# Attention rows interleaved over 16 partitions, three QT buffers, K in two zeroed halves

## The diff under test

The row order becomes lane c of every group of eight partitions (`c::LANES`), 16 partitions for each product of parts, with the heads in two halves of 64 partitions. `QT` is half as long and has three buffers. `KD` receives the K rows, and a new VectorE stage, `by_half`, multiplies it by a row mask into `KZ`, which holds K once with either half zeroed. Maxima are found in blocks of 64 queries (a row of the tile is one query and one of two heads), with keys 64 to 256 long, in 22 units. For batch 0 the maxima go back in two stages of four head pairs each. The loads for later stages are issued in batch 1, the first q rows of batch 0 by ScalarE's queue, and the positions of the order are new.

```diff
-        KT = [sb(f"KT{i}", [P, NKV, T], BF16) for i in range(2)]
+        KD = [sb(f"KD{i}", [P, GG, T], BF16) for i in range(2)]
+        KZ = [sb(f"KZ{i}", [P, HALVES, GG, T], BF16) for i in range(KBUF)]
...
-            QT = [attention.enter_context(nc.sbuf_tensor(f"QT{i}", [P, NH, T], BF16)) for i in range(2)]
+            QT = [attention.enter_context(nc.sbuf_tensor(f"QT{i}", [P, HP, 2 * T], BF16)) for i in range(KBUF)]
...
+                for part in range(3):
+                    sp.wait_ge(k_parts[part], b + 1)
+                    for c in (c for c, combo in enumerate(COMBOS) if combo[1] == part):
+                        sp.dma_start(kd[c::LANES, :, :], part_k[b % 2][64:, part, :]).then_inc(k_rows[b % 2], 16)
+                if b < KBUF:
+                    sp.wait_ge(init_qt[b], 1)
+                else:
+                    sp.wait_ge(st_done, SU * (b - KBUF + 1))
...
+                        if (b, part) not in ROWS_BY_ACT:
+                            sp.dma_start(qt[c::LANES, :, :], part_q[b % 2][:, part, :]).then_inc(q_rows[b % KBUF], 16)
+                if b + 2 < B:
+                    load_xT(b + 2)
-                if b == 0:
+                if b == 1:
+                    for a in range(B):
+                        load_ctxT(a)
                     for c in range(2):
                         load(w_in[:, c], w_ffn[c], ld_w[c])
                     load(x_s[:], x_tok, ld["x"])
...
+                pe.matmul(o[:, :, QB * i:], identb[:], later, start=True, stop=False, skip_group_check=True)
+                for j in range(per):
+                    p = p0 + j
+                    last = pe.matmul(o[:, HALVES * j:HALVES * (j + 1), :], qt[:, p, P * i:P * (i + 1)],
+                                     kz[:, :, p // 2, 0:keys], start=False, stop=True, skip_group_check=True)
...
-                pe.matmul(ST[n % 2][:, :], KT[i][:, g, kc * P:(kc + 1) * P],
-                          QT[i][:, REP * g:REP * (g + 1), q * P:(q + 1) * P], start=True, stop=True).then_inc(st_done, 1)
+                pe.matmul(ST[n % 2][:, :], KZ[b % KBUF][:, a, g, kc * P:(kc + 1) * P],
+                          QT[b % KBUF][:, 2 * g:2 * g + 2, q * 2 * P:(q + 1) * 2 * P], start=True, stop=True).then_inc(st_done, 1)
...
+STAGES = [[(0, 4), (4, 8)], [(0, 8)], [(0, 8)], [(0, 8)]]
...
+            def by_half(b, u):
+
+                v.wait_ge(mask_rows, 1)
+                v.wait_ge(k_rows[b % 2], ROWS * (b // 2 + 1))
+                if b >= KBUF:
+                    v.wait_ge(st_done, SU * (b - KBUF + 1))
+                for a in range(HALVES):
+                    last = ve.tensor_scalar(KZ[b % KBUF][:, a], KD[b % 2][:, :, :], rowmask[:, a:a + 1], None, ALU.mult)
+                    if a == 0:
+                        step(last)
+                last.then_inc(kz_done, 1)
```

More of the change, by code:

```diff
@@ L24 @@
 F32R = mybir.dt.float32r
+I32 = mybir.dt.int32
 BF16 = mybir.dt.bfloat16
@@ L49 @@
 COMBOS = [(0, 0), (0, 1), (1, 0), (1, 1), (0, 2), (2, 0)]
-MROW = len(COMBOS) * HD
+LANES = 8
+MLANE = len(COMBOS)
+HALVES = 2
+HH, GG = NH // HALVES, NKV // HALVES
+HP = HH // 2
+QB = 64
+QI = T // QB
+KBUF = 3
+GORDER = [0, 1, 4, 5, 2, 3, 6, 7]
+ROWS_BY_ACT = [(0, 0), (0, 1)]
 GUW = 2 * DC * P
@@ L56, with max_units, stage_units, stages_before @@
 SU = 24
+STAGES = [[(0, 4), (4, 8)], [(0, 8)], [(0, 8)], [(0, 8)]]
+def max_units(b):
+    units = []
+    for z, (p0, p1) in enumerate(STAGES[b]):
+        for i in range(QI):
+            per = min(512 // (HALVES * QB * (i + 1)), p1 - p0)
+            units += [(z, i, p, per) for p in range(p0, p1, per)]
+    return units
+MU = [max_units(b) for b in range(B)]
+MU0 = [sum(len(MU[a]) for a in range(b)) for b in range(B + 1)]
+def stage_units(b, z):
+    return MU0[b] + sum(1 for unit in MU[b] if unit[0] <= z)
+def stages_before(b, z=0):
+    return sum(len(STAGES[a]) for a in range(b)) + z
+def turns_of(b, z):
+    return sum(len(STAGES[a]) > z for a in range(b + 1))
 EARLY = WRING
@@ L66 @@
 STEPS = len(STEP)
-MX = [(-6.41, 0.807), (7.32, 0.501), (5.33, 0.577)]
+MX = [
[8 rows of a table added]
+]
 START = [
-    (-7.69, "PROJ", 0, 0), (-7.56, "proj", 0, 0), (-4.95, "turn_v", 0, 0), (8.63, "TURN_V", 0, 0),
-    (33.55, "proj", 1, 0), (45.36, "PROJ", 1, 0), (78.17, "MAX_PARTS", 0, 0), (93.54, "ROUTE", 0, 0),
-    (94.65, "route", 0, 0),
+    (-5.45, "proj", 0, 0), (-4.95, "turn_v", 0, 0), (8.13, "PROJ", 0, 0), (8.63, "TURN_V", 0, 0),
+    (33.55, "proj", 1, 0), (40, "BY_HALF", 0, 0), (45.36, "PROJ", 1, 0), (61.1, "MAX_PARTS", 0, 0),
+    (61.6, "ROUTE", 0, 0), (61.7, "route", 0, 0), (94, "MAX_PARTS", 0, 1), (95.678, "route", 0, 1),
+    (100.433, "ROUTE", 0, 1),
@@ L90 @@
+    (13.246, "times_v", 0, 0), (15.478, "WEIGHTS", 0, 0), (15.87, "xa_energy", 0, 0), (16.549, "ROUTE", 1, 0),
+    (16.557, "route", 1, 0), (17.493, "XA_ENERGY", 0, 0), (18.7, "times_v", 0, 1), (18.95, "times_v", 0, 2),
+    (21.613, "xa_flip", 0, 0), (21.65, "XA_FLIP", 0, 0), (21.742, "turn_v", 1, 0), (21.792, "TURN_V", 1, 0),
+    (22.309, "TIMES_V", 0, 0), (22.345, "XA_SCALE", 0, 0), (22.65, "PROJ", 2, 0), (26.34, "proj", 2, 0),
+    (37.587, "BY_HALF", 2, 0),
 ]
 BODY_1 = [
-    (-5.81, "times_v", -1, 3), (-5.39, "times_v", -1, 4), (1.69, "turn", -1, 0), (4.45, "TURN", -1, 0),
@@ L93 @@
[L93 to L97, removed]
@@ L103 @@
-    (31.58, "GATES", -1, 0),
+    (-77.478, "TURN_GATE", -2, 0), (-65.177, "TURN", -1, 0), (-5.81, "times_v", -1, 3), (-5.39, "times_v", -1, 4),
+    (1.69, "turn", -1, 0), (5.41, "times_v", -1, 5), (5.63, "turn", -1, 1), (5.757, "TIMES_V", -1, 1),
+    (6.52, "TURN", -1, 1), (6.986, "turn_gate", -2, 0), (8.653, "FLIP_Y", -1, 0), (9.473, "flip_y", -1, 0),
+    (10.31, "wo", -1, 0), (11.02, "NORM1", -1, 0), (12.02, "xa_qk", 0, 0), (12.082, "times_v", 0, 0),
+    (12.17, "XA_QK", 0, 0), (12.22, "times_v", 0, 1), (13.902, "NORM1", -1, 1), (14.691, "xa_energy", 0, 0),
@@ new lines @@
+    (16.268, "FLIP_X1", -1, 0), (16.63, "flip_x1", -1, 0), (17.149, "XA_ENERGY", 0, 0), (17.49, "times_v", 0, 2),
+    (19.263, "TIMES_V", 0, 0), (19.597, "xm", -1, 0), (20.46, "XA_SCALE", 0, 0), (20.599, "XA_FLIP", 0, 0),
+    (21.3, "xa_flip", 0, 0), (21.43, "TURN_V", 1, 0), (21.642, "turn_v", 1, 0), (21.737, "route", 1, 0),
+    (21.886, "MAX_PARTS", 1, 0), (21.924, "ROUTE", 1, 0), (21.954, "NORM2", -1, 0), (22.562, "NORM2", -1, 1),
+    (23.004, "WEIGHTS", 0, 0), (23.03, "PROJ", 2, 0), (23.34, "proj", 2, 0), (24.858, "flip_x2", -1, 0),
@@ new lines @@
+    (11.049, "wo", -1, 0), (12.047, "times_v", 0, 0), (12.293, "NORM1", -1, 0), (12.89, "XA_QK", 0, 0),
+    (13.037, "xa_qk", 0, 0), (13.06, "times_v", 0, 1), (13.273, "NORM1", -1, 1), (13.88, "xa_energy", 0, 0),
+    (15.229, "flip_x1", -1, 0), (15.785, "FLIP_X1", -1, 0), (16.24, "XA_ENERGY", 0, 0), (16.269, "times_v", 0, 2),
+    (16.459, "TIMES_V", 0, 0), (18.95, "xm", -1, 0), (19.018, "PROJ", 2, 0), (19.041, "XA_SCALE", 0, 0),
+    (19.391, "xa_flip", 0, 0), (19.515, "MAX_PARTS", 1, 0), (19.52, "NORM2", -1, 0), (21.48, "XA_FLIP", 0, 0),
@@ L148 @@
 ]
-LAST = [[(9.77, "LAST_NORM", 0, 0), (11.97, "LAST_NORM", 0, 1), (12.35, "STORE", 0, 0), (14.72, "STORE", 1, 0), (16.16, "LAST_NORM", 1, 0), (20.02, "LAST_NORM", 1, 1)],
-        [(10.03, "LAST_NORM", 0, 0), (11.17, "LAST_NORM", 1, 0), (12.49, "STORE", 0, 0), (14.15, "STORE", 1, 0), (21.53, "LAST_NORM", 0, 1), (21.95, "LAST_NORM", 1, 1)]]
+LAST = [
+    [
+        (9.77, "LAST_NORM", 0, 0), (13.306, "LAST_NORM", 0, 1), (13.763, "STORE", 0, 0), (15.72, "STORE", 1, 0),
+        (16.16, "LAST_NORM", 1, 0), (22.45, "LAST_NORM", 1, 1),
+    ],
+    [
+        (12.49, "STORE", 0, 0), (12.816, "LAST_NORM", 0, 0), (13.709, "LAST_NORM", 1, 0), (16.22, "STORE", 1, 0),
+        (19.332, "LAST_NORM", 0, 1), (22.95, "LAST_NORM", 1, 1),
+    ],
+]
 def program_order():
@@ L163, in program_order @@
     put(-100, START)
-    put(-100, [(50 + u, "mx", 0, u) for u in range(SU)])
     for b in range(B):
         put(100 * b, [(u, "at", b, u) for u in range(SU)])
-        if b + 1 < B:
-            m0, rate = MX[b]
-            put(100 * b, [(m0 + rate * u, "mx", b + 1, u) for u in range(SU)])
+        put(100 * b - 100, [(pos, "mx", b, u) for u, pos in enumerate(MX[b])])
         put(100 * b, [e for e in BODY[b] if 0 <= b + e[2] < B], b)
@@ L192, in build_layer @@
         identb = sb("identb", [P, P], BF16)
-        mask = sb("mask", [P, REP, P], BF16)
+        mask = sb("mask", [P, QB], BF16)
         sel = sb("sel", [3 * NW, NCH * P], BF16)
@@ L210, in build_layer @@
         part_k = [sb(f"part_k{i}", [P, 3, T], BF16) for i in range(2)]
-        KT = [sb(f"KT{i}", [P, NKV, T], BF16) for i in range(2)]
+        KD = [sb(f"KD{i}", [P, GG, T], BF16) for i in range(2)]
+        KZ = [sb(f"KZ{i}", [P, HALVES, GG, T], BF16) for i in range(KBUF)]
+        lane = sb("lane", [P, 1], I32)
+        rowmask = sb("rowmask", [P, HALVES])
         V = [sb(f"V{i}", [P, TC, NKV, 32]) for i in range(2)]
[L213 to L217, removed]
```

(202 more changed lines are left out.)

102 lines of the change are left out of this document (43 added, 59 removed), and 14 rows, old and new, of tables (FIRST_STEPS, MX).

## The computation

```python
# attention: NH, NKV, HD = 32, 8, 8
q, k, v = x @ wq, x @ wk, x @ wv            # 32, 8 and 8 heads of 8
att = einsum('bhqd,bhkd->bhqk', q, repeat(k, 4)) / sqrt(8)
att = softmax(where(causal_mask, -inf, att))
x = layernorm(x + (att @ repeat(v, 4)) @ wo)
# context: energy from ctx (4 x 256 x 128)
energy = (ctx @ Wq.T + bq) @ (ctx @ Wk.T + bk).T
x = layernorm(x + softmax(energy) applied to x)
# 8 experts of 176, the best 2 weighted, and a shared one of 352
x = layernorm(x + sum_e w_e * ((silu(x @ Wg_e.T) * (x @ Wu_e.T)) @ Wd_e.T) + shared(x))
```

## Baseline

| what | value |
|---|---|
| time, median of 3 runs | 371.96 us (369.52 to 372.48) |
| span of the profiled execution | 368.1 us |
| PE busy | 306.3 us (83%) |
| DVE busy | 200.0 us (54%) |
| ACT busy | 125.3 us (34%) |
| POOL busy | 117.9 us (32%) |
| QT rows, transfers of 128 KB | 24 |

### Profiler output for the unedited kernel

How to read it: one execution, slowest core, us unless ns; L and a number is a source line. 1 busy time by engine, 2 the same in 40 slices (tenths; PEclk the granted TensorE clock), 3 DMA queues, 4 the chain that set the end, 5 groups by cost and what they waited for, 6 DMA issues and landing times.

```text
span 368.1 us, 4760 instructions
## 1 busy us (share of the span) xinstructions
PE 306.3 (83%) x1710; PEld 198.3 (54%) x1710; DVE 200.0 (54%) x444; ACT 125.3 (34%) x234; POOL 117.9 (32%) x126
## 2 busy tenths in 40 slices
PE   7808679882599673989699899999999999999990
PEld 3404244341355441654434277777787777777770
DVE  7407969451289651778554159957344333332276
ACT  3100017663125504325456734335222222222220
POOL 7000004333022212222425324332366644222242
PEclk9867989998599968799679999999999999999996
DMA  5596510037200146000100011100022200000002
GB/s 171 78 140 172 67 35 2 18 69 81 37 0 2 26 75 77 1 0 2 48 0 3 1 43 45 43 2 0 3 85 87 85 0 2 0 1 2 0 31 85
DMA packets 11258, 14.90 MB, mean 40 GB/s; under 512 B 1505, under 2 KB 8513, under 8 KB 11106
## 3 DMA queue, kind: packets, MB, share of 16 engines
q1 hardware_dynamic: 11234, 14.59, 19.4%
HBM read 9.28 MB, written 1.05 MB: 28 GB/s over the span
## 4 chain that ended last, share of the span: by engine, by line
PE 43%; DVE 3%; ACT 2%; issue 1%; POOL 1%; POOLq 0%; DVEq 0%; ACTq 0%
PE bank L699 22%; PE bank L727 10%; PE bank L714 2%; PE bank L555 2%; PE bank L581 2%; PE bank L627 1%; PE bank L574 1%; ACT probs L778 1%; PE bank L567 1%; PE bank L538 1%; DVE stat L934 0%; POOL h_lo L1164 0%; DVE part_g L1036 0%; ACT xae L818 0%; DVE y L926 0%
## 5 line engine op out<-in xcount | busy, mean ns | idle before, releaser
L896 DVE TENSOR_REDUCE negmax<-bank 128x2 f32<-128x512 f32 (+1 forms) x96 | 62.9, 687 | 41.7 <-PE bank L504 37.8
L1146 POOL TENSOR_SCALAR_AFFINE_SELECT probs<-probs 128x512 f32<-128x512 f32 x64 | 40.5, 642 | 136.5 <-ACT probs L778 136.4
L778 ACT ACTIVATE probs<-bank 128x512 f32<-128x512 f32 x96 | 54.8, 597 | 65.6 <-PE bank L538 64.3
L1164 POOL TENSOR_TENSOR h_lo<-hid,h_hi 128x512 fp32r<-128x512 f32 (+1 forms) x28 | 36.3, 1298 | 62.8 <-ACT h_hi L741 62.8
L1099 DVE TENSOR_TENSOR hid<-bank,gu 128x512 f32<-128x512 f32 (+1 forms) x28 | 19.3, 691 | 40.4 <-PE bank L714 40.3
L502 PE MATMUL bank<-mask,identb 128*128 128x512 bf16 x32 | 15.8, 495 | 29.7 <-DMA QT<-part_q 28.9
L834 ACT ACTIVATE sg<-bank 128x512 f32<-128x512 f32 (+1 forms) x28 | 16.7, 597 | 65.8 <-PE bank L699 65.8
L538 PE MATMUL bank<-QT,KT 128*128 128x512 bf16 x96 | 35.2, 394 | 4.1 <-ACT probs L778 3.4
L699 PE MATMUL bank<-x2T_hi,w_hi 128*128 128x512 f32 (+1 forms) x112 | 38.1, 421 | 0.0
L699 PE MATMUL bank<-x2T_hi,w_lo 128*128 128x512 f32 (+1 forms) x112 | 35.3, 397 | 0.0
L699 PE MATMUL bank<-x2T_lo,w_hi 128*128 128x512 f32 (+1 forms) x112 | 35.2, 395 | 0.0
(11 more groups left out here) (122 smaller groups left out, 464.1 us busy)
## 6 DMA issues: line engine op xcount, KB each, us to landing
w_in<-w_ffn SPq DMA_DIRECT2D x14, 384.0 KB, 3.0
QT<-part_q SPq DMA_DIRECT2D x24, 128.0 KB
xT_s<-x_T SPq DMA_DIRECT2D x4, 256.0 KB, 3.6
x_s<-x_tok SPq DMA_DIRECT2D x1, 1024.0 KB, 15.4
out<-x_s SPq DMA_DIRECT2D x4, 256.0 KB, 2.0
KT<-part_k SPq DMA_DIRECT2D x24, 32.0 KB
ctxT_s<-ctx_T SPq DMA_DIRECT2D x4, 128.0 KB, 3.4
wqkv_s<-w_qkv SPq DMA_DIRECT2D x1, 384.0 KB, 3.2
```

Source lines behind the costliest of these rows:

```text
L778: nc.scalar.activation(probs[:, slot % RING, k, :], ST[n % 2][:, :], ACT.Exp, scale=SCALE).then_inc(exp_done, 1)
L896: ve.tensor_reduce(o, src, AX_X, ALU.max, negate=True).then_inc(max_done, 1)
L1146: gp.affine_select(out=t, in_=t, compare_op=ALU.is_ge, fill=0.0, base=0, pattern=[[0, REP], [1, P]], channel_multiplier=-1).then_inc(causa ...
L1164: gp.tensor_tensor(h_lo[n % 2][0:fn, :], hid[n % 2][0:fn, :], h_hi[n % 2][0:fn, :].bitcast(F32), ALU.subtract).then_inc(hlo_done, 1)
```

## Timing with the edit

The edit cost 5.4% of the run time.

The changed kernel takes 390.93 us (median of 4 runs, 389.33 to 393.49), the kernel before, run beside it, 370.76 us: a ratio of 1.0537, 95% interval 1.0478 to 1.0595. It is slower by 20 us, and the prediction was 341 us.

What follows compares the result with a forecast made beforehand. The prediction took the attention half, where TensorE waits for q rows, as what can move; 372 us less 15 (third buffer), 13 (start) and 3 (mask products) gave 341 us, range 328 to 356.

Steps and rivals of the forecast that it cites:

- the sum: Whole kernel: 372 us less 15 for q-row waits, 13 for the start and 3 for mask products makes 341 us.
- The named way to slower: the halves of K: VectorE's halves of K stand behind other work in every batch, 5 us lost each, start's gain gone: about 377 us; slower 0.05.
- The start, 13 us sooner: First score from 53.7 to near 41 us: rows 6 us sooner, two stages hide 5, fewer units and less masked work 2.
- The third buffer, 15 us: Batches 2 and 3: with three QT buffers q rows need not wait as before, nearly all of 15.4 us of TensorE idle back.
- Maxima even on VectorE: VectorE: maxima fall from 62.9 to about 56 us, zeroing K in halves gives back 4 to 6 us, so about even.
- 3 us from mask products: TensorE's mask products shrink, but mostly beside VectorE's waits, saving 3 us.

## Afterwards

### Why the prediction was wrong

The main cause: a GpSimd instruction that the sum left out. The causal select walks the block of exponentials by a pattern, and the interleaved heads cut its innermost run from 128 elements to 2. One select went from 642 to 2332 ns, 64 of them from 40.5 to 147.2 us. With the same elements selected in one run of 256, and nothing else altered (below: the repaired kernel), a select took 636 ns and the kernel 328.55 us in place of 390.93. So the pattern costs 62 us, and the rest of the change brings about 42 us, where the prediction had 31.

- **The step that failed: "the sum".** The prediction added changes of TensorE, VectorE and transfers and subtracted 31 us from 372. It had no term for GpSimd, which before the change was idle 136.5 us in front of the selects and ended no wait of TensorE. The select has the same bytes and the same shape in both kernels, and the prediction, which does not name it, left it at its old price. A pattern with three levels and a run of 128 took 652 ns, so levels are not what costs. A run of two neighbouring queries put into the kernel before made it 409.95 us from 371.29.
- **Why GpSimd's slack did not hide it.** Between first and last second-pass score GpSimd was busy 48.2 of 153.4 us before and 149.7 of 186.3 us after. Each masked block is needed by a product with V, and TensorE waited up to 5.1 us for one. VectorE's steps in SBUF became longer too: the scaling of the context weights took 1639 ns in place of 428 in the repaired kernel, and VectorE was busy 138.95 us in the stretch in place of 90.58. Of TensorE's waits in the stretch, 35.7 us ended with a VectorE step (10.0 in the repaired kernel) and 16.7 us stood before products with V (none). Moving the scaling alone to ScalarE gave back about 6 us. How the 62 us divide between late masked blocks and long VectorE steps stays open. TensorE, idle 58.6 us instead of 17.5 in the stretch, was also granted less clock (0.83 against 0.96) and needed 17 us more for the same products. The Trainium skill, in "SBUF — State Buffer", section "Who interferes with whom", says that VectorE and GpSimd share a port pair held as an exclusive lock for a whole instruction. The trace agrees in so far as VectorE's steps in SBUF became longer, while its maxima, which read a PSUM bank, took 639 ns in both kernels; that the port is the reason is not shown by a run. The delay can be longer than one GpSimd instruction: beside a train of selects of 0.62 us each, a VectorE step on two elements lasted 9.66 us.
- **The named way to slower: the halves of K.** Forecast as late work that costs 5 us in every batch. They took 805 ns each in the changed kernel and 526 in the repaired one, 6.1 and 3.9 us in all, and TensorE waited 1.0 us for them in either. The direction "slower" came from elsewhere. The 377 us given for this way are mis-added too: 341 and the lost 13 and 20 us make 374.
- **The start, 13 us sooner: right in direction, mis-sized by 3.** The first second-pass score came at 53.7 us before and at 37.4 in the repaired kernel. The first maximum, which stands behind the rows, came 8 us sooner (27.6 to 19.5 us), where 6 were forecast. The pieces (spread rows, two queues, later loads, two stages of maxima) were not tried one by one.
- **The third buffer, 15 us: the saving came, the reason was wrong.** The prediction held that the rows of batches 2 and 3 start late because a buffer must come free. All 28.9 us of waits for q rows went, but with two buffers the repaired kernel took 330.97 us, only 2.4 us more, and in the kernel before the transfers had waited for a free buffer just once, 2.1 us. That the term came out is luck. What changed is how soon the rows are there once issued: from the last issue of batch 2 to its first maximum 11.8 us passed before, and under 2 us with two buffers and the new rows, which go to 16 spread partitions in place of 8 neighbouring ones, 128 KB a transfer in both. The rate while they moved was 175 GB/s in the repaired kernel and 79 before, where a load of expert weights followed right behind them and shared that rate; the new order issues it ahead of them. That the spread is what sped the rows up fits, but neither it nor the load's place was tried by itself.
- **Maxima even on VectorE, 3 us from mask products: the first about right, the second open.** Maxima 62.9 to 52.6 us, halves 3.9 us. TensorE's busy time in the stretch of the scores fell by 11 us in the repaired kernel (121.65 to 110.62); how much of that is the granted clock, 0.89 to 0.96, and how much the smaller mask products is not separated.

### What to carry to other kernels

When a layout is changed for one engine, write down for every instruction that reads the tile how long its innermost run becomes, and price it from a row with that run, not from one with the same shape. A predicate that is linear in the position can often be written over the merged index, with the partition weighted to match, so that the run stays long. An engine at a third of its span is not free: compare its new busy time with the stretch in which its results are needed.

### What the runs showed that was not expected

- An affine select of 128x512 floats took 619 to 637 ns (median) with innermost runs of 128 or 256 and two or three levels, and 2312 to 2323 ns with runs of 2, whether the value steps by 1 or 0 in the run.
- Beside a train of GpSimd selects of 0.62 us each, one VectorE step lasted 9.66 us and ended with the train; its mean was 278 ns in the repaired kernel.
- The same GpSimd busy time, as 64 long or 256 short selects, gave nearly the same kernel: 390.93 and 387.74 us.
